# Turning the softmax scales behind the weighted values in two small attentions

**Profiler page.** One profiled execution on the slowest core, in us unless ns is written; L12 is line 12 of the kernel. 1 busy time (PEld: TensorE's weight loads), 2 busy tenths in 40 slices (PEclk: granted clock), 3 DMA queues, 4 the chain that ended last, 5 costly groups with the idle time before them and its releaser, 6 DMA issues.

```text
span 423.0 us, 8112 instructions; the slowest of 8 cores (421.1 to 423.0 us)
## 1 busy us (share of the span) xinstructions
PE 406.9 (96%) x2923; PEld 356.1 (84%) x2923; DVE 256.1 (61%) x566; ACT 232.8 (55%) x564; POOL 83.8 (20%) x142
## 2 busy tenths in 40 slices
PE   6999999999998999999999999999999999899897
PEld 6779999998997888989999989997767987666796
DVE  2657675666678465766656745573694672887421
ACT  4565574555566455554645754463594552897310
POOL 0703351331433032422312322001002201000000
PEclk9999999999999999999999999999999999999999
DMA  7899996444344244343534223679513389800000
GB/s 181 222 279 283 242 348 225 155 181 151 124 151 174 74 139 137 132 143 132 155 138 150 101 100 132 192 263 322 215 48 91 132 258 270 289 2 2 2 0 23
DMA packets 15543, 67.26 MB, mean 159 GB/s; under 512 B 1752, under 2 KB 2840, under 8 KB 9232
## 3 DMA queue, kind: packets, MB, share of 16 engines
q1 hardware_dynamic: 11058, 58.77, 42.4%
q10 hardware_dynamic: 4446, 7.97, 6.6%
HBM read 66.50 MB, written 0.23 MB: 158 GB/s over the span
## 4 chain that ended last, share of the span: by engine, by line
PE 85%; ACT 5%; DVE 4%; DMA 3%; issue 1%; POOL 0%; ACTq 0%; DVEq 0%
PE bank_proj L251 11%; PE bank_proj L253 11%; PE bank_proj L252 11%; PE bank_proj L629 6%; PE bank_o L661 5%; PE bank_x L251 4%; PE bank_x L253 3%; PE bank_x L252 3%; PE bank_o L691 3%; PE bank_s L691 3%; PE bank_t L646 2%; DMA raw<-in_ctxT 2%; PE bank_o L802 2%; ACT ps L1101 2%; PE bank_s L782 2%; PE bank_t L782 2%
## 5 line engine op out<-in xcount | busy, mean ns | idle before, releaser
L1204 DVE TENSOR_TENSOR piece_low<-raw,piece_high 128x512 fp32r<-128x512 f32 x100 | 71.5, 738 | 10.2 <-ACT piece_high L940 10.2
L1597 POOL TENSOR_SCALAR p<-p,rinv 112x376 f32<-112x376 f32 x32 | 39.2, 1226 | 161.5 <-DVE rinv L1304 161.5
L940 ACT CAST piece_high<-raw 128x512 fp32r<-128x512 f32 x100 | 59.6, 621 | 3.8 <-DMA raw<-in_block 1.8
L251 PE MATMUL bank_proj<-ctxT_high,piece_high 128*128 128x376 f32 (+1 forms) x144 | 48.8, 339 | 2.3 <-DVE ctxT_low L1310 1.4
L252 PE MATMUL bank_proj<-ctxT_low,piece_high 128*128 128x376 f32 (+1 forms) x144 | 48.2, 335 | 0.0
L253 PE MATMUL bank_proj<-ctxT_high,piece_low 128*128 128x376 f32 (+1 forms) x144 | 48.2, 335 | 0.0
L251 PE MATMUL bank_proj<-vblock_high,ctxT_high 128*126 128x512 f32 (+1 forms) x120 | 46.6, 388 | 0.7 <-DVE vblock_low L1204 0.4
L253 PE MATMUL bank_proj<-vblock_high,ctxT_low 128*126 128x512 f32 (+1 forms) x120 | 45.9, 383 | 0.0
L252 PE MATMUL bank_proj<-vblock_low,ctxT_high 128*126 128x512 f32 (+1 forms) x120 | 45.8, 381 | 0.0
L978 ACT ACTIVATE kT_high<-bank_proj,cols 128x375 fp32r<-128x375 f32 x32 | 18.3, 572 | 40.4 <-PE bank_proj L253 40.4
L1204 DVE TENSOR_TENSOR vblock_low<-raw,vblock_high 128x512 fp32r<-128x512 f32 x38 | 31.2, 828 | 12.0 <-ACT vblock_high L940 12.0
(11 more groups left out here) (236 smaller groups left out, 864.4 us busy)
## 6 DMA issues: line engine op xcount, KB each, us to landing
raw<-in_block SPq DMA_DIRECT2D x32, 1024.0 KB, 6.3
qraw<-in_qw ACTq DMA_DIRECT2D x29, 256.0 KB, 3.7
raw<-in_m0up SPq DMA_DIRECT2D x4, 1024.0 KB, 5.0
raw<-in_m1up SPq DMA_DIRECT2D x4, 1024.0 KB, 7.8
raw<-in_block SPq DMA_DIRECT2D x8, 256.0 KB, 4.7
row<-in_rows SPq DMA_DIRECT2D x8, 224.0 KB, 10.7
raw<-in_l1q SPq DMA_DIRECT2D x1, 1024.0 KB, 9.2
raw<-in_l1kl SPq DMA_DIRECT2D x1, 1024.0 KB, 6.6
```

The costliest lines, as they stand in the source:

```text
L251: pe.matmul(out, sh, mh, start=first, stop=False)
L940: nc.scalar.copy(split_piece(u)[0], raw_piece(u)).then_inc(w_high, 1)
L1204: nc.vector.tensor_tensor(low, raw_piece(u), high, ALU.subtract).then_inc(w_split, 1)
L1597: nc.gpsimd.tensor_scalar(p[:, n % 2, 0:SKB], p[:, n % 2, 0:SKB], rinv[:, n % 2:n % 2 + 1], None, ALU.mult).then_inc(p_normed, 1)
```

**Starting point.**

| | before |
|---|---|
| time, median of 3 runs | 424.94 us (424.54 to 425.07) |
| the profiled execution's own time | 424.9 us |
| its span on the slowest core (core 2) | 423.0 us |
| granted TensorE clock, all cores | 0.999 to 1.0 of full speed |
| stretch 302 to 322 us (layer 1's attention): busy PE, DVE, ACT, POOL | 18.82, 14.53, 14.55, 0.00 us |
| stretch 363 to 376 us (layer 2's attention): busy PE, DVE, ACT, POOL | 11.54, 11.72, 12.89, 0.00 us |
| stretch 376 to 390 us (layer 2's attention, later) | 13.20, 10.79, 12.16, 0.00 us |

**Computes.**

```python
# layer 0: two cross attentions (16 heads of 128) and an MLP: most of the time
# layer 1: the latents x attend to [context, x]; 16 heads of 32
attn = softmax(q @ k.T / scale + mask)      # 112 x 487 for each head
out  = (attn @ v) @ out_w + out_b
...                                         # residual, rmsnorm, MLP with GELU
# layer 2: grouped-query attention, 32 query heads of 16, 8 key heads, 375 context rows
attn = softmax(scores + mask)               # 112 x 376 for each head
out  = (attn @ v) @ Wo + bo
...                                         # residual, layernorm
# layer 3: h + alpha * cross attention with one head of 512
```

**Change tried.** GpSimd does the spreading copy in place of VectorE. TensorE turns the scales after the weighted values of the round, between heads 1 and 2, and not ahead of head 0. In layer 2 VectorE copies the turned scales out, in layer 1 still ScalarE, now after its second exponential. VectorE does `chunk_out` ahead of its two copies of turned weights, not behind them.

```diff
 class Attention:
-    def __init__(self, layer, groups, per, keys, tiles):
+    def __init__(self, layer, groups, per, keys, tiles, scaler):
...
         for k in range(groups + 2):
+            mine = [("T", HG * (k - 1) + r) for r in range(HG) if 0 <= k - 1 < groups]
+            self.turns += mine[:HG // 2]
             if self.ends(k - 2) is not None:
                 self.turns.append(("R", self.ends(k - 2)))
-            if 0 <= k - 1 < groups:
-                self.turns += [("T", HG * (k - 1) + r) for r in range(HG)]
-        self.by_act = [what == "R" or n % HG < HG // 2 for what, n in self.turns]
+            self.turns += mine[HG // 2:]
+        self.scaler = scaler
+        self.reader = [scaler if what == "R" else "act" if n % HG < HG // 2 else "dve" for what, n in self.turns]
...
-SMALL = {"1": Attention("1", 4, 1, KEYS1, KT + 1), "2": Attention("2", 8, 2, SKP, KT)}
+SMALL = {"1": Attention("1", 4, 1, KEYS1, KT + 1, "act"), "2": Attention("2", 8, 2, SKP, KT, "dve")}
...
                     for k in range(1, a.groups + 4):          # TensorE
                         if k < a.groups:
                             scores(a, k, keys_of)
-                        if a.ends(k - 2) is not None:
-                            turn_scales(a, a.ends(k - 2))
                         if k - 1 < a.groups:
                             turn_weights(a, HG * (k - 1))
                             turn_weights(a, HG * (k - 1) + 1)
                         if 0 <= k - 2 < a.groups:
                             weigh(a, k - 2, values_of)
+                        if a.ends(k - 2) is not None:
+                            turn_scales(a, a.ends(k - 2))
...
                     for k in range(1, a.groups + 2):          # ScalarE
-                        if a.ends(k - 2) is not None:
-                            scales_out(a, a.ends(k - 2))
...
                         if k < a.groups:
-                            for r in range(1, HG):
+                            weights(a, HG * k + 1)
+                        if a.ends(k - 2) is not None and a.scaler == "act":
+                            scales_out(a, a.ends(k - 2))
+                        if k < a.groups:
+                            for r in range(2, HG):
                                 weights(a, HG * k + r)
...
-                def scales_made(a, at):                       # VectorE
+                def inverses(a, at):
...
                     nc.vector.reciprocal(invs[:, own], sums[:, own]).then_inc(s["recip"], 1)
-                    dve.wait_ge(s["recip"], at + 1)
-                    if at >= 2:
-                        dve.wait_ge(s["r_done"], at - 1)
-                    wide = P // heads
-                    nc.vector.tensor_copy(spread[:, at % 2, :]...)
...
                 def chunk_out(a, at):
                     dve.wait_ge(s["pv_done"], (at + 1) * a.per)
-                    dve.wait_ge(s["turn_act"], a.count(("R", at)))
+                    if a.scaler == "dve":
+                        dve.wait_ge(s["r_done"], at + 1)
+                        nc.vector.tensor_copy(scales[:, at % 2, :], turn_banks[a.at(("R", at)) % 2][:, 0:SQ]
+                                              ).then_inc(s["turn_dve"], 1)
+                    dve.wait_ge(s["turn_" + a.scaler], a.count(("R", at)))
...
+                        if a.ends(k - 2) is not None:
+                            chunk_out(a, a.ends(k - 2))
                         if k - 1 < a.groups:
                             weights_out(a, HG * (k - 1) + 2)
                             weights_out(a, HG * (k - 1) + 3)
-                        if a.ends(k - 2) is not None:
-                            chunk_out(a, a.ends(k - 2))
...
+                def inverses_spread(a):                       # GpSimd, once for each small attention
+                    for at in range(C):
+                        pool.wait_ge(s["recip"], at + 1)
+                        if at >= 2:
+                            pool.wait_ge(s["r_done"], at - 1)
+                        nc.gpsimd.tensor_copy(spread[:, at % 2, :]...).then_inc(s["spread_made"], 1)
```

More of the change, by code:

```diff
@@ L227, in count @@
         i = self.at(turn)
-        return sum(a == self.by_act[i] for a in self.by_act[:i + 1])
-SMALL = {"1": Attention("1", 4, 1, KEYS1, KT + 1), "2": Attention("2", 8, 2, SKP, KT)}
+        return sum(a == self.reader[i] for a in self.reader[:i + 1])
+SMALL = {"1": Attention("1", 4, 1, KEYS1, KT + 1, "act"), "2": Attention("2", 8, 2, SKP, KT, "dve")}
 RESIDUALS = (("bo1", 0), ("bo2", 1), ("fc2", 2), ("l1_o", 3), ("l1_m2", 4), ("l2_o", 5))
@@ L771, in turn_bank_free @@
                     if m >= 2:
-                        pe.wait_ge(s["turn_act" if a.by_act[m - 2] else "turn_dve"], a.count(a.turns[m - 2]))
+                        pe.wait_ge(s["turn_" + a.reader[m - 2]], a.count(a.turns[m - 2]))
                     else:
@@ L1400, in scales_made @@
                     nc.vector.reciprocal(invs[:, own], sums[:, own]).then_inc(s["recip"], 1)
-                    dve.wait_ge(s["recip"], at + 1)
-                    if at >= 2:
-                        dve.wait_ge(s["r_done"], at - 1)
-                    wide = P // heads
-                    nc.vector.tensor_copy(spread[:, at % 2, :].rearrange("p (r o w) -> p r o w", r=HG, w=wide),
-                                          invs[:, own].rearrange("p (o r) -> p r o", r=HG).unsqueeze(3)
-                                          .broadcast_to((SQ, HG, a.per, wide))).then_inc(s["spread_made"], 1)
                 def weights_out(a, n):
@@ L1428, in attend @@
                             if r == 2 and a.ends(k - 1) is not None:
-                                scales_made(a, a.ends(k - 1))
+                                inverses(a, a.ends(k - 1))
                             if k < a.groups:
                                 maximum(a, HG * k + r, mask, scale)
+                        if a.ends(k - 2) is not None:
+                            chunk_out(a, a.ends(k - 2))
                         if k - 1 < a.groups:
@@ L1603, in _ @@
                         do[step[0]](*step[1:])
+                def inverses_spread(a):
+                    s, heads = small[a.layer], HG * a.per
+                    wide = P // heads
+                    for at in range(C):
+                        pool.wait_ge(s["recip"], at + 1)
+                        if at >= 2:
+                            pool.wait_ge(s["r_done"], at - 1)
+                        nc.gpsimd.tensor_copy(spread[:, at % 2, :].rearrange("p (r o w) -> p r o w", r=HG, w=wide),
+                                              invs[:, at * heads:(at + 1) * heads].rearrange("p (o r) -> p r o", r=HG)
+                                              .unsqueeze(3).broadcast_to((SQ, HG, a.per, wide))).then_inc(s["spread_made"], 1)
                 pool.wait_ge(w_done, NHEAD)
@@ L1610, in _ @@
                     residual_row(n)
+                    if RESIDUALS[n][0] in ("l1_o", "l2_o"):
+                        inverses_spread(SMALL[RESIDUALS[n][0][1]])
                     if RESIDUALS[n][0] == "l1_m2":
```

**Effect.** New time over old: 1.0046, so close to no change.

| | before | after |
|---|---|---|
| time, median of 7 runs each | 424.72 us | 426.49 us |
| ratio, 95% interval | | 1.0046 [1.0033, 1.0059] |
| spans of the eight cores in the profiled execution | 421.1 to 423.0 us | 422.7 to 426.4 us |
| start of layer 1's stretch, median of the cores | 288.76 us | 288.77 us |
| layer 1's stretch | 33.10 us | 34.09 us |

A forecast was written before the change was run, and what follows sets the result against it. The prediction took TensorE, ordered by the emptying of two turning banks, to bound both small attentions. Layer 1's +0.7 and layer 2's +0.6 and +0.3 summed to +1.6 us, taken as +1.3: 426.2 us, range 424.2 to 427.4.

The forecast's parts named there:

- TensorE and the order of the banks set the pace: Both small attentions: TensorE is hardly idle, ordered by which turning bank is emptied; neither VectorE's nor ScalarE's sum sets the pace.
- the fourth turn waits for ScalarE's copy behind the second exponential: Layer 1's rounds: the fourth turn reuses the scales' bank, starting near 311.37 instead of 310.79; about 0.5 us lost in two rounds.
- 0.3 back at the end: Layer 1's last rounds: the product precedes the last copies, so a wait behind featT goes; 0.3 back, layer net +0.7 us.
- the fourth turn waits for VectorE's copy behind four maxima: Layer 2's rounds: the fourth turn starts near 372.93 instead of 372.76; +0.2 in three rounds, +0.6 us.
- The end of layer 2: +0.3: Layer 2's end: weighting starts 0.2 earlier, then scales' turning, a 0.25 copy and only then the product; +0.3 us.
- GpSimd's spreading costs nothing: Both small attentions: GpSimd's spreading copy has a whole round to finish, so it costs nothing.
- The sum of +1.6 us, cut to +1.3 for slack: Whole kernel: the layers' terms sum to +1.6 us, taken as +1.3 because some waits overlap slack.
- The way to the other side: Earlier first turn lets ScalarE run 0.2 us ahead in seven rounds, absorbing the fourth turn's wait: 423.6 us; no separate chance.

**Why the prediction was right, and where it was not.**

The main cause: the turned (transposed) scales share two PSUM banks with the turned weights, and were moved between the second and the third of a round's four turns. So the third turn falls in the bank of the second, which ScalarE has only just begun to empty, and the fourth in the bank of the scales, which are copied out late. That lengthened two rounds of layer 1 by 0.65 and 0.63 us and three rounds of layer 2 by 0.63 us in all. The second cause is the order of work at the end of layer 2: the scales are turned and copied behind the last weighting of the values and not beside it, which cost 0.52 us. With what was won elsewhere, each of the two attentions grew by 1.0 us (33.10 to 34.09, 37.62 to 38.63), and the kernel from 424.72 to 426.49 us. With layer 2's scales in another bank, and the order of work as changed, 0.81 us came back there, all of it in the rounds; with ScalarE's copy of the scales ahead of one exponential in layer 1, 0.91 came back; with the last scales turned and copied before the last weighting is done, the 0.52.

Point by point:

- *TensorE and the order of the banks set the pace, not the sums of the other engines.* Right in the main: TensorE was idle for 0.87 and 0.68 us more in the two attentions, and busy for 0.16 and 0.34 more. A small exception: with the spreading alone moved to GpSimd, layer 2 was 0.10 us shorter, as one round of it was 0.14 shorter, so VectorE's sum did count there. It was priced at zero.
- *Layer 1: the fourth turn waits for ScalarE's copy behind the second exponential, 0.5 us in each of two rounds, and 0.3 back at the end.* Right in mechanism. The rounds lost 0.65 and 0.63 us (3.98 to 4.63, 3.92 to 4.55), and the end gave back 0.23. Most of the miss is in the working: its own start times for the fourth turn, 310.79 and 311.37, are 0.58 apart and not 0.5, and measured from the scores that turn started 0.62 later (4.12 us behind them, not 3.50). That the third turn now waits too (0.29 us of idle time) was not seen; it is hidden behind the fourth turn's wait. With the copy of the scales moved ahead of the exponential it comes to light: the rounds were still 0.19 and 0.16 us longer than before the change.
- *Layer 2: the fourth turn waits for VectorE's copy behind four maxima, 0.2 us in three rounds.* This step failed, though its sum came out: the rounds lost 0.23, 0.24 and 0.16 us, where the rows that it was worked out from give 0.17 each. The fourth turn does start 0.14 us behind the end of that copy. But with the copy moved ahead of the fourth maximum only 0.12 of the 1.01 us came back, because the third turn, 0.31 us ahead of the fourth in that run, had itself been held up for 0.30 us by ScalarE's copy of the second turned weights. With the scales in a bank of their own, where the third turn no longer waits for that copy, two rounds won 0.37 us each. Two waits ended within 0.1 us of each other, and the prediction named only one.
- *The end of layer 2: +0.3.* The mechanism was right (turning and copy in a row behind the weighting), the size too small: 0.52 us. The weighting was to start 0.2 sooner, but it waits for VectorE's copy of the last turned weights, and started 0.08 sooner (3.14 us behind the last group's first turn, not 3.22). Behind it, 0.60 was added for turning and copy, where 0.5 was reckoned. Turning the last scales ahead of the weighting gave back 0.21 us, and copying them beside it the other 0.31.
- *GpSimd's spreading costs nothing.* Right: with the spreading alone moved to GpSimd the kernel took 0.9993 [0.9976, 1.0009] of the time before. The Trainium skill, in "PSUM — Partial Sum Buffer", section "The four PSUM rules", has GpSimd unable to touch PSUM. The spreading goes from SBUF to SBUF and takes it 0.29 us a piece (VectorE 0.23), while the copy of the turned scales, out of PSUM, stayed with ScalarE or VectorE. The trace agrees as far as it goes: GpSimd's instructions in it touch no bank.
- *The sum of +1.6 us, cut to +1.3 for slack.* There was no such slack: the two stretches grew by 2.0, the median by 1.8. That the predicted 426.2 lies only 0.3 us from the measured 426.49 is in part luck: the forecast change was 1.3 and the measured one 1.8, but the forecast started from 424.94, the median of three runs, and the median of seven was 424.72.
- *The way to the other side, that ScalarE runs 0.2 us ahead and absorbs the fourth turn's wait,* did not happen. In layer 2 ScalarE's copy of the second turned weights came only 0.09 us sooner in the round (2.20 us behind the scores, not 2.29), and it is itself what the third turn now waits for.

Layer 2 adds up: the round in which VectorE no longer spreads 0.14 shorter, the three rounds 0.63 longer, the end 0.52 longer, together 1.01 us. Layer 1 on one core: the first round 0.06 shorter, two rounds 1.28 longer, the end 0.23 shorter, together 0.99 us, where that core's stretch grew by 1.03.

**What to carry to other kernels.**

Where turns alternate between two banks, an extra turn put into the row changes which reader every later turn waits for; write down bank and reader of each turn before and after, and take the wait of all of them, not only that of the moved one's neighbour. A short copy is priced by what stands ahead of it on its engine: here a copy of 0.24 us, moved ahead of one exponential, made two rounds shorter by about 0.45 us each. And at the end of a loop, where nothing is left to overlap with, work that the last product needs belongs ahead of the matmuls before it, and its reader must not wait for those matmuls first: in layer 2 the first of these gave 0.21 us, the second 0.31.

**What was not expected of the hardware.**

Two waits in a row can hide each other within 0.1 us: with VectorE's copy in front of the fourth turn done sooner, three rounds gave 0.12 us in all, since 0.30 us of waiting for ScalarE remained ahead of it. From the end of ScalarE's copy out of a bank to the start of the turn that it releases it was 0.14 or 0.15 us each time, whatever was copied: 371.52 + 0.43 to 372.09, 309.62 + 0.24 to 310.00 and 308.50 + 0.52 to 309.17 with the change, 372.45 + 0.43 to 373.02 with the scales in their own bank. And GpSimd's copy of 112 x 128 elements took 0.29 us against VectorE's 0.23, a smaller gap than between their additions of 112 x 512 elements, 1.28 against 0.69 us.
